# Transposes of normalized tokens moved from TensorE to VectorE in a fused audio tower

## The diff under test

In groups 1 to 15, the eight TensorE transposes of the normalized tokens (`pe_xnT`, `pe_x2T`) and the two ScalarE evictions after them are gone. VectorE writes `xnT` and `x2n` itself: each of 4 quarters of the partitions (32 tokens) is transposed by 4 operations (one for each 32 channels) into another quarter, 16 operations for each normalization, at the pairs in the table `XT`. The statistics, reciprocal root and normalize steps of the first normalization stand two pairs earlier; of the second, the root and normalize steps stand one pair earlier and the gate and what follows one pair later. The pairs that reuse an x3 buffer after three pairs go from 3 to 8 to 28 to 33. Group 0 keeps its TensorE transposes, so its step counts differ from the other groups'. `HEAD`, where the loop body is cut, goes from 7 to 5.

```diff
-HEAD = 7
+HEAD = 5
...
-        x2n = sb("x2n", [P, GT])
+        x2n = sb("x2n", [P, XW])
...
+            def transposed(g, norm, row):
+
+                base = (g - 1) * N_XT + norm * (N_XT // 2)
+                dve.wait_ge(s_dv, g * N_DV + DV["xn1" if norm == 0 else "xn2"])
+                i = XT_ROWS[norm][row]
+                if norm == 1 and row == 2:
+                    dve.wait_ge(s_xt, base + 2 * (P // BK))
+                for c in range(P // BK):
+                    if norm == 0:
+                        o = xnT[c * BK:(c + 1) * BK, :, i * BK:(i + 1) * BK]
+                    else:
+                        at = i // 2 * T + i % 2 * BK
+                        o = x2n[c * BK:(c + 1) * BK, at:at + GT].rearrange("p (a u) -> p a u", a=PT)[:, :, 0:BK]
+                    nc.vector.transpose(o, xn[i * BK:(i + 1) * BK, :, c * BK:(c + 1) * BK]).then_inc(s_xt, 1)
...
+                            for norm, row in XT.get(q, ()):
+                                transposed(g + 1, norm, row)
...
                 if name == "pe_pT":
-                    pe.wait_ge(s_ac, g * 8 + AC["xnT"])
+                    if isinstance(g, int) and g == 0:
+                        pe.wait_ge(s_ac, AC0["xnT"])
+                    else:
+                        pe.wait_ge(s_xt, g * N_XT - N_XT // 2)
+                        pe.wait_ge(s_ac, ac_at(g - 1, "combT"))
...
                 if name == "pe_gate":
-                    pe.wait_ge(s_ac, g * 8 + AC["x2T"])
+                    if isinstance(g, int) and g == 0:
+                        pe.wait_ge(s_ac, AC0["x2T"])
+                    else:
+                        pe.wait_ge(s_xt, g * N_XT)
...
-X3_SLOT = [0, 1, 2, 0, 1, 2] + [q % X3_SLOTS for q in range(NQ - 6)]
+X3_TURN = [0, 1, 2, 0, 1, 2] + [q % X3_SLOTS for q in range(NQ - 6)]
+X3_SLOT = [X3_TURN[(q - 25) % NQ] for q in range(NQ)]
...
+N_XT = 32
+XT_ROWS = ((0, 1, 2, 3), (1, 3, 0, 2))
+XT = {8: ((0, 0),), 9: ((0, 1), (0, 2)), 10: ((0, 3),), 20: ((1, 0),), 21: ((1, 1), (1, 2)), 22: ((1, 3),)}
+
+RUN = {"tail": 8, "append": 30, "var1": 5, "rstd1": 6, "xn1": 7, "pe_pT": 12, "pT": 12,
        "pe_score": 13, "pe_v": 15, "sub": 13, "exp": 15, "v": 16, "pe_out": 17, "h2": 17, "var2": 18,
-       "rstd2": 19, "xn2": 20, "pe_x2T": 22, "x2T": 22, "pe_gate": 23, "score": 23, "top": 23, "gsub": 23,
-       "taken": 24, "gexp": 24, "comb": 25, "pe_combT": 28, "combT": 28}
+       "rstd2": 18, "xn2": 19, "pe_gate": 24, "score": 24, "top": 24, "gsub": 24,
+       "taken": 25, "gexp": 25, "comb": 26, "pe_combT": 29, "combT": 29}
```

More of the change, by code:

```diff
@@ L55 @@
 BK = 32
+XW = GT + T + BK
 NQ = 2 + NE // 2
@@ L264, in audio_tower @@
         s_tail = sem("s_tail")
+        s_xt = sem("s_xt")
         s_xr = sem("s_xr")
@@ L295, in wait_apart, with pe_at, ac_at @@
             nc.vector.memset(spare[:, place:place + 1], 0.0)
+        def pe_at(g, name):
+            return PE0[name] if isinstance(g, int) and g == 0 else (g - 1) * N_PE + PE0["combT"] + PE1[name]
+        def ac_at(g, name):
+            return AC0[name] if isinstance(g, int) and g == 0 else (g - 1) * N_AC + AC0["combT"] + AC1[name]
         block = ctx.enter_context(nc.Block())
@@ L394, in store_comb @@
             def store_comb(g):
-                sp.wait_ge(s_ac, g * 8 + AC["combT"])
+                sp.wait_ge(s_ac, ac_at(g, "combT"))
                 for h in range(2):
@@ L626, in act_step @@
                 if name == "xnT":
-                    act.wait_ge(s_pe, g * 8 + 1)
+                    act.wait_ge(s_pe, pe_at(g, "xnT"))
                     nc.scalar.activation(xnT[:].rearrange("p a b -> p (a b)"), pa[:], ACT.Copy).then_inc(s_ac, 1)
                 if name == "pT":
-                    act.wait_ge(s_pe, g * 8 + 2)
+                    act.wait_ge(s_pe, pe_at(g, "pT"))
                     nc.scalar.activation(pT[:].rearrange("p a b -> p (a b)"), pa[:], ACT.Copy).then_inc(s_ac, 1)
@@ L637, in act_step @@
                 if name == "x2T":
-                    act.wait_ge(s_pe, g * 8 + 6)
-                    compact(x2n[:], pa[:]).then_inc(s_ac, 1)
+                    act.wait_ge(s_pe, pe_at(g, "x2T"))
+                    compact(x2n[:, 0:GT], pa[:]).then_inc(s_ac, 1)
                 if name == "score":
-                    act.wait_ge(s_pe, g * 8 + 7)
+                    act.wait_ge(s_pe, pe_at(g, "gate"))
                     nc.scalar.activation(score[0:TT, :, 0:NE],
@@ L648, in act_step @@
                 if name == "combT":
-                    act.wait_ge(s_pe, g * 8 + 8)
+                    act.wait_ge(s_pe, pe_at(g, "combT"))
                     after(act, s_comb, 32 * g)
@@ L658, in append @@
             def append(g):
-                act.wait_ge(s_ac, g * 8 + AC["x2T"])
+                if isinstance(g, int) and g == 0:
+                    act.wait_ge(s_ac, AC0["x2T"])
+                else:
+                    act.wait_ge(s_xt, g * N_XT)
                 after(act, s_tail, g)
-                nc.scalar.activation(xr[:, bass.ds(HEADROOM - g * GB, GT)], x2n[:], ACT.Copy).then_inc(s_xr, 1)
+                nc.scalar.activation(xr[:, bass.ds(HEADROOM - g * GB, GT)], x2n[:, 0:GT], ACT.Copy).then_inc(s_xr, 1)
             def x_high(g):
@@ L666, in x_high @@
                 if isinstance(g, int) and g == 0:
-                    act.wait_ge(s_ac, AC["x2T"])
+                    act.wait_ge(s_ac, AC0["x2T"])
                     src = x2n[:, 0:w]
@@ L706, in pairs @@
                         for name in NAMES:
-                            if q == RUN[name]:
+                            if q == RUN.get(name):
                                 act_step(g + 1, name)
@@ L900, in dve_step @@
                 if name == "sub":
-                    dve.wait_ge(s_pe, g * 8 + 3)
+                    dve.wait_ge(s_pe, pe_at(g, "score"))
                     for b in range(2):
@@ L915, in dve_step @@
                     for b in range(2):
-                        dve.wait_ge(s_ac, g * 8 + AC["exp"] - 1 + b)
+                        dve.wait_ge(s_ac, ac_at(g, "exp") - 1 + b)
                         r = slice(b * TP, (b + 1) * TP)
@@ L922, in dve_step @@
                     dve.wait_ge(s_dv, base + DV["v"] - 1)
-                    dve.wait_ge(s_pe, g * 8 + 4)
+                    dve.wait_ge(s_pe, pe_at(g, "v"))
                     nc.vector.tensor_tensor(v_sb[:], pa[:].rearrange("p (a o) -> p a o", a=PT),
@@ L926, in dve_step @@
                 if name == "h2":
-                    dve.wait_ge(s_pe, g * 8 + 5)
+                    dve.wait_ge(s_pe, pe_at(g, "out"))
                     if first:
@@ L938, in dve_step @@
                 if name == "top":
-                    wait_apart(dve, s_ac, g * 8 + AC["score"], 2)
+                    wait_apart(dve, s_ac, ac_at(g, "score"), 2)
                     for p in range(PT):
@@ L957, in dve_step @@
                     dve.wait_ge(s_dv, base + DV["taken"])
-                    dve.wait_ge(s_ac, g * 8 + AC["gexp"])
+                    dve.wait_ge(s_ac, ac_at(g, "gexp"))
                     k = DV["comb"]
@@ L1154, in pe_step @@
                 if name == "pe_xnT":
-                    after(pe, s_ac, g * 8)
                     transpose_group(xn, pa, g, DV["xn1"]).then_inc(s_pe, 1)
                 if name == "pe_pT":
-                    pe.wait_ge(s_ac, g * 8 + AC["xnT"])
+                    if isinstance(g, int) and g == 0:
[3 more added lines that the diff above has]
+                        pe.wait_ge(s_ac, ac_at(g - 1, "combT"))
                     nc.tensor.matmul(pa[:], qk_sb[:], xnT[:].rearrange("p a b -> p (a b)"), start=True,
@@ L1161, in pe_step @@
                 if name == "pe_score":
-                    pe.wait_ge(s_ac, g * 8 + AC["pT"])
+                    pe.wait_ge(s_ac, ac_at(g, "pT"))
                     for p in range(PT):
@@ L1273, in _ @@
             pairs(0, range(EARLY, EARLY + 1), prev=False)
-            pe.wait_ge(s_ac, AC["combT"])
+            pe.wait_ge(s_ac, AC0["combT"])
             pe.wait_ge(s_kept0, 3)
@@ L1314 @@
 N_DV = _n
-AC = {"xnT": 1, "pT": 2, "exp": 4, "x2T": 5, "score": 6, "gexp": 7, "combT": 8}
-RUN = {"tail": 8, "append": 30, "var1": 7, "rstd1": 8, "xn1": 9, "pe_xnT": 11, "xnT": 11, "pe_pT": 12, "pT": 12,
+AC0 = {"xnT": 1, "pT": 2, "exp": 4, "x2T": 5, "score": 6, "gexp": 7, "combT": 8}
+AC1 = {"pT": 1, "exp": 3, "score": 4, "gexp": 5, "combT": 6}
+N_AC = 6
+PE0 = {"xnT": 1, "pT": 2, "score": 3, "v": 4, "out": 5, "x2T": 6, "gate": 7, "combT": 8}
+PE1 = {"pT": 1, "score": 2, "v": 3, "out": 4, "gate": 5, "combT": 6}
+N_PE = 6
+N_XT = 32
+XT_ROWS = ((0, 1, 2, 3), (1, 3, 0, 2))
+XT = {8: ((0, 0),), 9: ((0, 1), (0, 2)), 10: ((0, 3),), 20: ((1, 0),), 21: ((1, 1), (1, 2)), 22: ((1, 3),)}
+RUN = {"tail": 8, "append": 30, "var1": 5, "rstd1": 6, "xn1": 7, "pe_pT": 12, "pT": 12,
        "pe_score": 13, "pe_v": 15, "sub": 13, "exp": 15, "v": 16, "pe_out": 17, "h2": 17, "var2": 18,
```

(4 more changed lines are left out.)

## What the kernel has to compute

```python
h = tok_ref(x, W, b)                     # signature features, 128 x 63 tokens of 128 channels
h = h + attn(layernorm(h), Wq, Wk, Wv)   # softmax over axis 1, the queries
h = h + ffn(layernorm(h))

def ffn(xf):                             # 64 experts of 64 hidden units, top 6, and a shared one
    scores = xf @ w_gate.T
    top_vals, top_idx = jax.lax.top_k(scores, 6)
    comb = zeros(T, 64).at[arange(T)[:, None], top_idx].set(softmax(top_vals))
    x1 = silu(einsum('td,eid->tei', xf, w1)); x3 = einsum('td,eid->tei', xf, w3)
    y = einsum('tei,eid->ted', x1 * x3, w2)
    routed = einsum('ted,te->td', y, comb)
    shared = silu(xf @ w_sg.T) * (xf @ w_su.T) @ w_sd.T
    return routed + shared
```

## Where the time went without the edit

| | |
|---|---|
| three runs | 1691.37, 1691.86, 1692.79 us |
| profiled execution | 1690.72 us, span 1688.9 us |
| TensorE busy | 1661.4 us (98%) |
| VectorE, ScalarE, GpSimd busy | 77%, 49%, 59% |
| granted TensorE clock | 0.999 |
| matmul of 128x512, mean of one | 387 to 416 ns, overlapped |
| VectorE product and low part | 689 and 672 ns each |
| VectorE's idle time before the product | 257.5 us, ended by GpSimd's scaling |
| VectorE transpose of 128x512, of 128x384 | 717 ns, 572 ns |

### Profiler output for the unedited kernel

One profiled execution on the slowest core, in us unless ns is written; L12 is line 12 of the kernel. 1 busy time (PEld: TensorE's weight loads), 2 busy tenths in 40 slices (PEclk: granted clock), 3 DMA queues, 4 the chain that ended last, 5 costly groups with the idle time before them and its releaser, 6 DMA issues.

```text
span 1688.9 us, 30688 instructions
## 1 busy us (share of the span) xinstructions
PE 1661.4 (98%) x7957; PEld 1372.1 (81%) x7957; DVE 1292.6 (77%) x2997; ACT 831.8 (49%) x1477; POOL 989.5 (59%) x1126
## 2 busy tenths in 40 slices
PE   6999999999999999999999999999999999999998
PEld 4888888888878888888888888888888888888886
DVE  8888888888757777777777777777777777777765
ACT  2111111111136666666656666666656666665664
POOL 5666666665515555565565556566566556556565
PEclk9999999999999999999999999999999999999999
DMA  3111011100014655555565645565565565556563
GB/s 99 30 29 29 28 29 29 29 19 9 16 43 107 133 125 127 139 124 124 127 136 118 137 118 126 122 148 116 124 127 127 125 139 124 122 130 133 114 139 81
DMA packets 170270, 164.70 MB, mean 98 GB/s; under 512 B 77604, under 2 KB 106012, under 8 KB 170240
## 3 DMA queue, kind: packets, MB, share of 16 engines
q1 hardware_dynamic: 170240, 164.35, 42.7%
HBM read 149.82 MB, written 14.45 MB: 97 GB/s over the span
## 4 chain that ended last, share of the span: by engine, by line
PE 90%; DMA 3%; issue 2%; DVE 2%; POOL 2%; SPq 1%; ACT 0%; POOLq 0%; DVEq 0%; ACTq 0%
PE x_ps L1199 7%; PE u_ps L1052 7%; PE u_ps L1054 7%; PE u_ps L1053 7%; PE x_ps L1209 7%; PE x_ps L1200 7%; PE x_ps L1205 6%; PE x_ps L1213 6%; PE x_ps L1206 6%; PE y_ps L1241 6%; PE y_ps L1238 6%; PE y_ps L1239 6%; PE u_ps L1074 3%; DMA cbb<-routing_weights 3%; PE ta_ps L1061 2%
## 5 line engine op out<-in xcount | busy, mean ns | idle before, releaser
L542 POOL TENSOR_TENSOR scaled<-sig,cbb 128x512 f32<-128x512 f32 (+1 forms) x512 | 648.5, 1274 | 479.0 <-ACT sig L684 427.9
L989 DVE TENSOR_TENSOR x_ps<-x_ps,scaled 128x512 f32<-128x512 f32 (+1 forms) x512 | 351.2, 689 | 257.5 <-POOL scaled L542 254.0
L690 ACT ACTIVATE hid_hi<-x_ps 128x512 fp32r<-128x512 f32 (+1 forms) x544 | 322.2, 592 | 247.6 <-DVE x_ps L989 234.7
L684 ACT ACTIVATE sig<-x_ps 128x512 f32<-128x512 f32 (+1 forms) x544 | 321.8, 592 | 173.1 <-PE x_ps L1209 114.4
L995 DVE TENSOR_TENSOR hid_lo<-x_ps,hid_hi 128x512 fp32r<-128x512 f32 (+1 forms) x544 | 365.8, 672 | 26.8 <-ACT hid_hi L690 25.1
L1199 PE MATMUL x_ps<-x_hi,w_hi 128*128 128x512 f32 (+1 forms) x544 | 226.4, 416 | 0.6 <-ACT sig L684 0.5
L588 ACT ACTIVATE at_hi<-ta_ps 128x512 fp32r<-128x512 f32 x63 | 37.7, 598 | 374.0 <-PE t_ps L1063 374.0
L1241 PE MATMUL y_ps<-hid_lo,w_hi 128*128 128x512 f32 (+1 forms) x544 | 210.9, 388 | 0.3 <-DVE hid_lo L995 0.3
L1205 PE MATMUL x_ps<-x_hi,w_hi 128*128 128x512 f32 (+1 forms) x544 | 210.9, 388 | 0.1
L1209 PE MATMUL x_ps<-x_lo,w_hi 128*128 128x512 f32 (+1 forms) x544 | 210.7, 387 | 0.0
L1200 PE MATMUL x_ps<-x_hi,w_lo 128*128 128x512 f32 (+1 forms) x544 | 210.6, 387 | 0.0
(11 more groups left out here) (148 smaller groups left out, 2416.5 us busy)
## 6 DMA issues: line engine op xcount, KB each, us to landing
cbb<-routing_weights SPq DMA_DIRECT2D x240, 512.0 KB, 6.1
chunk<-ffw SPq DMA_DIRECT2D x16, 408.0 KB, 3.3
cbb<-routing_weights SPq DMA_DIRECT2D x14, 384.0 KB, 5.0
h_tokens<-h_sb SPq DMA_DIRECT2D x63, 64.0 KB, 1.5
h_attended<-h SPq DMA_DIRECT2D x32, 126.0 KB
h2c<-h_attended SPq DMA_DIRECT2D x60, 64.0 KB, 2.2
out<-y_sb SPq DMA_DIRECT2D x60, 64.0 KB, 3.7
h_tok<-h_tokens SPq DMA_DIRECT2D x30, 126.0 KB
```

The source lines that it names most:

```text
L542: nc.gpsimd.tensor_tensor(scaled[:, j, 0:w], sig[:, j, 0:w], cbb[:, k % 2, (q - 2) % BATCH, 0:w], ALU.mult).then_inc(s_sc, 1)
L684: nc.scalar.activation(sig[:, SIG_SLOT[q], 0:width(g)], x1_ps[:, q % 2, 0:width(g)], ACT.Silu).then_inc(s_silu, 1)
L690: nc.scalar.activation(hid_hi[:, k, 0:width(g)], x3_ps[:, X3_SLOT[q], 0:width(g)], ACT.Copy).then_inc(s_hi, 1)
L989: nc.vector.tensor_tensor(hid, hid, factor, ALU.mult).then_inc(s_h, 1)
```

## On the chip

New time over old: 1.083, so slower.

After the change the kernel takes 1832.83 us (median of four runs, 1831.45 to 1833.2), before it 1692.15 us: a ratio of 1.083 with an interval of [1.0816, 1.0843]. The profiled execution took 1831.45 us, its span is 1829.6 us.

A forecast was written before the change was run, and what follows sets the result against it. TensorE was taken to bound the stretch: waits of some 5 us a group, taken as 3.8, against 0.95 saved, net 2.9 us, times 15, gave 43 us more, 1735 us, range 1700 to 1762.

The forecast's parts named there:

- TensorE gets back about 14 us: Expert-block pairs on TensorE: four transposes and their disturbance take about 0.47 us; two of them in each of 15 groups go.
- a transpose costs between 0.215 and 0.28 us: VectorE's 32 transposes a group: 3.4 to 4.5 us for each 16, put into three pairs with 0.84 us left each.
- both chains of the sum: Steps of the second normalization up to the gate, 2.5 us of waiting or more, and of the first, 0.8 to 1.9 late.
- The low end: Lower bound for one VectorE transpose: 0.215 us, a statistics operation over as many elements, 0.86 / 4.
- the chain to the gate: Second normalization: root, scaling, product, normalize, three product and low-part pairs, 16 transposes; TensorE waits 2.5 us or more.
- The high end: Upper bound for one VectorE transpose: 0.28 us, from 717 and 572 ns at 512 and 384 columns, carried down to 128.
- the waits sum to some 5 us a group and partly overlap, so they count as 3.8: TensorE's waits in each group: some 5 us against 0.95 saved; taken as 3.8, net 2.9 us, times 15.
- The chain to the first attention product: First normalization, summed like the second: forecast 0.8 to 1.9 us late.
- the discount for overlap: Waits of a group: some 5 us lowered to 3.8 because they partly overlap.
- the reciprocal root of the second normalization stands ahead of the next scaling on GpSimd, and the normalize operations end as before: Second normalization: root ends at 1056.25, scaling 1.3 and product 0.6 follow, normalize operations of 1.6 us end near 1059.7.
- the three-pair reuse of x3 buffers now lies behind the routing weights and costs 1.4 us more a group: Pairs 28 to 33: low part ends 8.2 us after its pair began, TensorE allows 6.8, so 1.4 us is lost.

## Looking back

### Why the direction was right and the size was wrong

The main cause of the 141 us is the time of the 32 VectorE transposes a group: with 30 of them left out, and all else as changed, the kernel took 1739.2 us instead of 1832.8, so they cost 93.6 us. They stand in VectorE's list ahead of the low parts, each of which frees an x3 buffer (the buffer in which TensorE makes the second factor of the product), and TensorE stops for that buffer. The whole, as differences of successive runs: 1692.5 us before, +14.1 for the widened x2n, -12.1 for the TensorE transposes gone, +23.8 for the turn of the x3 buffers, +20.9 for the other moved places, +93.6 for the VectorE transposes, is 1832.8 us. That the parts reach the total follows from how they are taken; in another order single terms could differ, since waits partly hide each other.

**Forecast: TensorE gets back about 14 us.** Right. With the widened tile in both, the kernel went from 1706.6 to 1694.5 us, 12.1 us, when the TensorE transposes went and nearly no VectorE transpose came.

**Forecast: a transpose costs between 0.215 and 0.28 us.** Too low; this mis-sized term feeds both chains of the sum. It costs 0.335 us from start to start, so 16 take 5.4 us and not 3.4 to 4.5. The low end, from which the 5 us of waits were summed, was the cost of a statistics operation that overlaps its neighbours (0.86 us for four); with 0.335 us the same sums give 4.5 us for the chain to the gate and 2.8 us for the first, 8.7 us of waits a group with the x3 buffers' 1.4, and 8.0 were measured. The high end, the durations of two large transposes carried down, lay near the duration of 0.303 us and lacked the gap to the next start. These small ones each read one quarter of the partitions (32 of 128) and write another, and in the trace none starts before the one ahead has ended (0.303 us of operation, 0.335 from start to start). The Trainium skill, page "VectorE: DVE Perf Modes", section "Two Vector instructions with no wait between them", gives a model in which an operation whose input or output starts in another quarter than the one before is held until all earlier ones are finished. The trace agrees with the model: nearly every one of the 16 changes quarter, and each starts at least 0.03 us behind the end of the one ahead. No run here kept the quarters the same, so that they are the reason is not shown.

**Forecast: the waits sum to some 5 us a group and partly overlap, so they count as 3.8.** Wrong, on top of the mis-sized transpose. The waits of a group are 8.0 us, and 1.1 us more goes in the matmuls that follow a wait, which start 0.11 us later than usual; the sum had no term for these. The chain to the first attention product was forecast 0.8 to 1.9 us late and TensorE lost 0.06 + 1.81 + 0.52 us there; the chain to the gate was forecast to cost 2.5 us or more and cost 1.53 + 0.46 + 1.82 + 0.45. Most of the gap between 3.8 and 8.0 is the price of the transposes; the discount for overlap is 1.2 us of it, 18 us over 15 groups, and nothing justified it: the three stretches lie many pairs apart, VectorE has caught up between them, and within one stretch TensorE stops at the x3 buffers first and again at the step that needs the transposes.

**Forecast: the reciprocal root of the second normalization stands ahead of the next scaling on GpSimd, and the normalize operations end as before.** The mechanism was seen, and its price was counted only toward the gate. It also delays the low part that stands behind the normalize operations, and TensorE, four pairs on, waits for that buffer: 1.44 us a group even with the transposes left out. With 30 of 32 VectorE transposes left out, the moved places other than the x3 turn cost 20.9 us. With all transposes in, it is the 1.53 us at the head of the chain to the gate, whose waits are 4.3 us in all where the forecast's sums give 4.5 with the true price of a transpose; so there it is part of that sum and not on top of it. Putting the root back behind the scaling in the changed kernel gained 4.6 us, which prices this step badly: the normalize operations then ran beside a scaling and took 3.06 us instead of 1.46.

**Forecast: the three-pair reuse of x3 buffers now lies behind the routing weights and costs 1.4 us more a group.** Right, within 0.2 us. The turn alone, put into a kernel that had every step at its old pair and nearly no VectorE transposes, took it from 1694.5 to 1718.3 us, 1.6 us a group.

**Not in the prediction at all.** The widened x2n moves the tiles behind it by 384 bytes, and the matmuls of undisturbed pairs start 0.231 and not 0.2267 us apart on average. Alone this took the kernel from 1692.5 to 1706.6 us; with the hidden tiles (hid_hi and hid_lo, the split product that TensorE reads) and what lies behind them set back to their exact old addresses, and x2n still wide, the time was 1692.3 us. The 14.1 us are about 1.0 us a group; the changed kernel shows the same pace. The diff showed the widening, and the kernel has an unused tile named `align` ahead of the hidden tiles, which should have been read as a warning.

### What to carry to other kernels

Operations moved to an engine with idle time are free only where they fit between the deadlines of its queue: lay their full duration, not an overlapped one, beside the slack of the few pairs they are put into, and count each place where the bounding engine then stops, without a discount when the places lie apart. A later or earlier step delays everything that stands behind it in its engine's list, buffer releases first of all. When a tile changes size, look at what lies behind it, and compare the pace of undisturbed matmuls before looking at waits.

### What the runs showed of the hardware

- The pace of 128x512 matmuls depends on where tiles lie. A pair of nine took 2.04 us with hid_hi at byte 189312 of a partition, 2.08 us with it at 189696, and 2.09 us at 189344, at a granted clock of 1.00 in each. Even at the first address the pair behind the gate's matmuls took 2.16 us, 0.09 of it the restart. Moving it lengthened the start distances behind the matmuls that read x_hi (228 to 235 ns at byte 189696) as much as behind those that read hid_hi (227 to 232). At the fast place hid_hi and x_hi (byte 123776) begin equally far, 896 bytes, behind a multiple of 2048; which rule lies behind this is open, as three places are few, and rep and y_sb moved along with the hidden tiles.
- A matmul that TensorE had to wait for is followed by a longer start distance, 0.34 us for 0.23, so each wait costs 0.11 us more than it lasts.
- VectorE's normalize operation of 333 ns took up to 1318 ns when it began while GpSimd was scaling; the products and low parts, which read PSUM, kept their 0.69 us beside the same scaling.
- A VectorE transpose of 32x128 f32 takes 303 ns, and 335 ns from start to start; one of 128x512, which reads PSUM, takes 717 ns. Sixteen times the area costs little more than twice the time, so the small form is the costly one.
